# Selective scan and mixture of experts on eight cores: order of the B rows, the two first states, the last pair, the fourth split and the last sum

### What is the reference?

```
xr, z = split(x @ W_in.T)
xs = silu(conv(xr) + conv_b)
dt_r, b, c = split(xs @ W_x.T)                    # 64, 16, 16
dt = softplus(dt_r @ W_dt.T + b_dt);  a = -exp(A_log)
h_t = exp(dt_t * a) * h_{t-1} + (dt_t * xs_t) * b_t      # per channel and state
y_t = sum_s h_t[s] * c_t[s] + D * xs_t
x = layernorm(x + (y * silu(z)) @ W_out.T)
w = softmax over the two best experts of x @ Wr + br
x = layernorm(x + sum_e w_e * (gelu(x @ W1_e + b1_e) @ W2_e + b2_e))
```

### What does the change do?

- The copy of the warm B rows out of the projection's bank comes first on VectorE; `fold` and `turn_pick` go behind the sums of `dt`. The turn of the B rows (`bw_bank`) on TensorE moves behind the start sums, and `skip_in(0)` goes behind the first states.
- Of states 0 and 1, first both late halves are made, then both early halves, each state with a bank of its own; the copies into `b_warm` and one of the zeroings come ahead of the last early half.
- TensorE's warm-up has two products in place of three.
- The last pair's product with C, and the gate of both chunks, are done in halves, with sums and projection in halves behind them; `gate_y(0)` goes into the middle of scan 8; `residual(1)` goes behind `sum_pair(15)`.
- In chunk 1 four experts are split ahead of the first weighing in place of three, and the first layer runs one expert further ahead from the second expert on.
- GpSimd adds x1 (both its parts, turned) and expert 6 to the total; TensorE's last sum has two addends in place of four.

```diff
@@ GpSimd
+            def add_x1():
+                pool.wait_ge(y_taken, 1)
+                pool.wait_ge(x1t_lo_done, CHUNKS)
+                for k, part in enumerate((x1t_hi, x1t_lo)):
+                    if k > 0:
+                        pool.wait_ge(ffn_added, TERMS + k)
+                    pool.tensor_tensor(total[1][:], total[1][:], part[1][:].bitcast(F32), ALU.add).then_inc(ffn_added, 1)
...
             add_term(8)
+            add_x1()
             add_expert(1)
             add_expert(2)
             power(ln2_step, LN, ln2_pow, vareps2, rstd2)
-            for e in range(3, NE - 2):
+            for e in range(3, NE - 1):
                 add_expert(e)
@@ ScalarE
-            for s in range(BY_DVE):
-                for k, half in enumerate((LATE, EARLY)):
+            for k, half in enumerate((LATE, EARLY)):
+                for s in range(BY_DVE):
                     act.wait_ge(later_ready, k + 1)
-                    act.wait_ge(*((f_dve, 2 * (s - 1) + k + 1) if s > 0 else (dt_m_ready, k + 1)))
-                    act.activation(warm_decay[k], later_bank[:, half], ACT.Exp, scale=a_neg[:, s:s + 1]).then_inc(e_ready, 1)
+                    act.wait_ge(*((f_dve, s + 1) if k > 0 else (dt_m_ready, s + 1)))
+                    act.activation(warm_decay[s], later_bank[:, half], ACT.Exp, scale=a_neg[:, s:s + 1]).then_inc(e_ready, 1)
@@ VectorE
             conv_taps(3)
-            dve.wait_ge(mats_loaded, 16)
-            dve.tensor_tensor(fold[:], ident[:, 0:Q], ident[:, Q:P], ALU.add).then_inc(picks_set, 1)
-            dve.tensor_reduce(turn_pick[:], ...)
+            def states_cleared():
+                dve.wait_ge(b_warm_ready, 1)
+                dve.wait_ge(b_warm_cleared, 1)
+                for j in range(2):
+                    ins = dve.tensor_copy(b_warm[:, :, j::2, j], bw_bank[:, :, j::2])
+                ins.then_inc(warm_copied, 1)
+                dve.wait_ge(warm_copied, 2)
+                dve.memset(h0_rows_bank[0], 0.0).then_inc(h0_cleared[0], 1)
...
             dve.tensor_tensor(dt_after[:, 0], dt_after[:, 1], dt_w[:, 1], ALU.add).then_inc(late_summed, 1)
+            dve.wait_ge(mats_loaded, 16)
+            dve.tensor_tensor(fold[:], ident[:, 0:Q], ident[:, Q:P], ALU.add).then_inc(picks_set, 1)
+            dve.tensor_reduce(turn_pick[:], ...)
...
-            for s in range(BY_DVE):
-                for k, half in enumerate((LATE, EARLY)):
-                    dve.wait_ge(e_ready, 2 * s + k + 1)
-                    dve.tensor_tensor(ef[s][:, half], warm_decay[k], u_w[:, half], ALU.mult).then_inc(f_dve, 1)
+            for k, half in enumerate((LATE, EARLY)):
+                for s in range(BY_DVE):
+                    if k + s == BY_DVE:
+                        states_cleared()
+                    dve.wait_ge(e_ready, BY_DVE * k + s + 1)
+                    dve.tensor_tensor(ef[s][:, half], warm_decay[s], u_w[:, half], ALU.mult).then_inc(f_dve, 1)
...
                 for g in range(DG):
+                    if n == NP and g == 2:
+                        gate_y(0)
                     ins = dve.tensor_tensor_scan(h[n % RING][:, g], ...)
...
+                if n == PAIRS - 1:
+                    for i in range(DH):
+                        two = slice(2 * i, 2 * i + 2)
+                        rows = c_rows.unsqueeze(1).to_broadcast([P, 2, TC])
+                        dve.tensor_tensor(hc[n % RING][:, two], h[n % RING][:, two], rows, ALU.mult).then_inc(*((hc_done, 1) if i else (hc_half, 1)))
+                    return
...
-                dve.tensor_tensor(gated_y[:], ysum_bank.rearrange("p (h t) -> p h t", h=DH), gate[:, :, tokens(c)],
-                                  ALU.mult).then_inc(gated, 1)
+                for i in range(DH):
+                    dve.tensor_tensor(gated_y[:, i], ysum_bank[:, i * TC:(i + 1) * TC], gate[:, i, tokens(c)],
+                                      ALU.mult).then_inc(*((gated, 1) if i else (gated_half, 1)))
...
-            for e in range(FFN_AHEAD):
+            for e in range(EXPERTS_HELD):
                 split_hidden(e)
             for e in range(NE):
                 weigh(e)
-                if e + FFN_AHEAD < NE:
-                    split_hidden(e + FFN_AHEAD)
+                if e + EXPERTS_HELD < NE:
+                    split_hidden(e + EXPERTS_HELD)
@@ TensorE
-            for _ in range(3):
+            for _ in range(2):
                 pe.matmul(banks[7], warmup[:, 0:P], warmup[:, 0:512], start=True, stop=True)
...
             steps_of_warm(0).then_inc(v_w_ready, 1)
-            for t in range(TILES):
-                ins = pe.matmul(bw_bank[:, t, :], b_warm_rows[:, t * P:(t + 1) * P], ident[RK:RK + NS, RK:RK + NS], start=True, stop=True)
-            ins.then_inc(b_warm_ready, 1)
...
             def out_projection(c):
-                pe.wait_ge(gated, c + 1)
-                for t in range(NT):
-                    for i in range(DH):
+                for i in range(DH):
+                    pe.wait_ge(*((gated, c + 1) if i else (gated_half, c + 1)))
+                    for t in range(NT):
...
             def sum_turn():
+                pe.wait_ge(ffn_added, TERMS + NE)
                 for t in range(NT):
                     w = slice(t * P, (t + 1) * P)
-                    pe.matmul(sum_bank[:, w], ident, x1[:, NT + t, :], start=(t == 0), stop=False)
-                pe.wait_ge(y_taken, NE - 1)
-                for t in range(NT):
-                    w = slice(t * P, (t + 1) * P)
-                    pe.matmul(sum_bank[:, w], weighted[(NE - 2) % 2][:, w], ident, start=False, stop=False)
-                pe.wait_ge(ffn_added, TERMS + NE - 3)
-                for t in range(NT):
-                    w = slice(t * P, (t + 1) * P)
-                    pe.matmul(sum_bank[:, w], total[1][:, w], ident, start=False, stop=False)
+                    pe.matmul(sum_bank[:, w], total[1][:, w], ident, start=(t == 0), stop=False)
...
-            skip_in(0)
             rows_of_b(0)
+            for t in range(TILES):
+                ins = pe.matmul(bw_bank[:, t, :], ...)
+            ins.then_inc(b_warm_ready, 1)
             start_state(0)
             start_state(1)
             turn_states(0)
             rows_for(0)
+            skip_in(0)
...
+            sum_pair(15)
             residual(1)
-            sum_pair(15)
             out_projection(1)
...
-            for e in range(NE):
+            second_layer(1, 0)
+            first_layer(1, FFN_AHEAD)
+            for e in range(1, NE):
                 second_layer(1, e)
-                if e + FFN_AHEAD < NE:
-                    first_layer(1, e + FFN_AHEAD)
+                if e == 1:
+                    first_layer(1, FFN_AHEAD + 1)
+                if e + FFN_AHEAD + 1 < NE:
+                    first_layer(1, e + FFN_AHEAD + 1)
             sum_turn()
```

More of the change, by code:

```diff
@@ L214, in mamba_moe_half @@
             sem("warmup_set"), sem("dve_set"), sem("pool_set"), sem("wr_split"), sem("select_set"), sem("picks_set"),
-            sem("d_diag_ready"), sem("h0_cleared"))
+            sem("d_diag_ready"), [sem(f"h0_cleared{i}") for i in range(2)])
         xr_ready, conv_begun, conv_step = sem("xr_ready"), sem("conv_begun"), sem("conv_step")
@@ L230, in mamba_moe_half @@
         drive_done, scan_done, hc_done, hc_summed = sem("drive_done"), sem("scan_done"), sem("hc_done"), sem("hc_summed")
+        hc_half, gated_half = sem("hc_half"), sem("gated_half")
         h0_copied, b_warm_cleared = sem("h0_copied"), sem("b_warm_cleared")
@@ L434, in add_term @@
                 pool.tensor_tensor(total[0][:], total[0][:], weighted[m % 2][:], ALU.add).then_inc(ffn_added, 1)
+            def add_x1():
[5 more added lines that the diff above has]
+                    pool.tensor_tensor(total[1][:], total[1][:], part[1][:].bitcast(F32), ALU.add).then_inc(ffn_added, 1)
             def add_expert(e):
                 pool.wait_ge(y_taken, e + 1)
-                if e > 1:
-                    pool.wait_ge(ffn_added, TERMS + e - 1)
+                pool.wait_ge(ffn_added, TERMS + e + 1)
                 pool.tensor_tensor(total[1][:], total[1][:], weighted[e % 2][:], ALU.add).then_inc(ffn_added, 1)
@@ L712, in _ @@
             conv_taps(3)
-            dve.wait_ge(mats_loaded, 16)
-            dve.tensor_tensor(fold[:], ident[:, 0:Q], ident[:, Q:P], ALU.add).then_inc(picks_set, 1)
-            dve.tensor_reduce(turn_pick[:], ident.rearrange("p (t r) -> p r t", t=TILES)[:, 0:2, :], AX_X, ALU.add).then_inc(picks_set, 1)
             def u_of_warm(k, half):
@@ L728, in _ @@
             dve.tensor_tensor(dt_after[:, 1], dt_w[:, TILES - 2], dt_w[:, TILES - 1], ALU.add).then_inc(late_summed, 1)
[L729 to L733, removed]
             dve.wait_ge(bc_rounded, 1)
@@ L738, in _ @@
             dve.tensor_tensor(dt_after[:, 0], dt_after[:, 1], dt_w[:, 1], ALU.add).then_inc(late_summed, 1)
+            dve.wait_ge(mats_loaded, 16)
```

(27 more changed lines are left out.)

### Where does the old version spend its time?

One profiled execution on the slowest core, in us unless ns is written; L12 is line 12 of the kernel. 1 busy time (PEld: TensorE's weight loads), 2 busy tenths in 40 slices (PEclk: granted clock), 3 DMA queues, 4 the chain that ended last, 5 costly groups with the idle time before them and its releaser, 6 DMA issues.

```text
span 168.5 us, 2735 instructions; the slowest of 8 cores (165.7 to 168.5 us)
## 1 busy us (share of the span) xinstructions
PE 140.8 (84%) x970; PEld 96.5 (57%) x970; DVE 134.5 (80%) x230; ACT 98.1 (58%) x183; POOL 84.1 (50%) x66
## 2 busy tenths in 40 slices
PE   5996499965799677985979999999998888999780
PEld 2333257520353334433739778777786778999670
DVE  5079747569989999999799999999993389499932
ACT  3098615498997996185484962545541288676300
POOL 3849801759999999994033542616210330013211
PEclk9999968795558997558585999999999999999999
DMA  4600001999960000000000000000000000720101
GB/s 116 192 0 0 0 0 29 202 189 286 329 280 4 0 0 4 0 0 0 0 0 4 2 0 2 4 0 0 0 2 0 4 0 2 200 54 0 31 4 31
DMA packets 4268, 8.30 MB, mean 49 GB/s; under 512 B 589, under 2 KB 2718, under 8 KB 4126
## 3 DMA queue, kind: packets, MB, share of 16 engines
q1 hardware_dynamic: 4110, 8.08, 17.4%
q10 hardware_dynamic: 144, 0.05, 0.1%
HBM read 6.54 MB, written 0.27 MB: 40 GB/s over the span
## 4 chain that ended last, share of the span: by engine, by line
DVE 42%; PE 20%; issue 16%; ACT 8%; POOL 7%; DMA 4%; DVEq 1%; POOLq 0%; ACTq 0%
DVE h L778 16%; DVE AB L763 7%; POOL ef L414 6%; PE bank L953 3%; PE bank L1039 3%; DMA weight<-route_scratch 3%; DVE hc L788 2%; DVE weight L703 2%; PE AB L1180 2%; ACT ef L551 2%; DVE fold L714 2%; DVE hidden_lo L883 2%; DVE hidden_hi L886 2%; PE bank L977 2%; DVE xs_m L703 1%
## 5 line engine op out<-in xcount | busy, mean ns | idle before, releaser
L778 DVE TENSOR_TENSOR_SCAN h<-abar,carry,AB 128x256 f32<-128x256 f32 x60 | 39.9, 728 | 2.3 <-ACT carry L578 1.9
L414 POOL TENSOR_TENSOR ef<-ef,u_w 128x1024 f32<-128x1024 f32 x14 | 32.5, 2393 | 2.8 <-ACT ef L551 2.8
L1039 PE MATMUL bank<-hc,fold 128*64 128x256 f32 x128 | 21.6, 468 | 4.0 <-DVE hc L788 3.8
L788 DVE TENSOR_TENSOR hc<-h,AB 128x1024 f32<-128x1024 f32 x16 | 19.5, 1221 | 1.5 <-PE AB L1046 0.9
L763 DVE TENSOR_TENSOR AB<-u_both,AB 128x1024 f32<-128x1024 f32 x16 | 19.6, 1223 | 0.0
L561 ACT ACTIVATE abar<-dt_both,a_neg 128x1024 f32<-128x1024 f32 x15 | 16.9, 1147 | 2.3 <-DVE h L778 2.3
L1120 PE MATMUL C<-x1t_hi,w_lo 128*128 128x256 f32 x48 | 15.3, 318 | 0.7 <-DVE hidden_lo L888 0.3
L551 ACT ACTIVATE ef<-C,a_neg 128x1024 f32<-128x1024 f32 x14 | 15.7, 1128 | 0.0
L1039 PEld LDWEIGHTS bank<-hc,fold 128*64 128x64 f32 x128 | 9.5, 163 | 10.3 <-DVE hc L788 5.4
L434 POOL TENSOR_TENSOR total<-total,weighted 128x256 f32<-128x256 f32 x8 | 5.9, 737 | 16.5 <-ACT weighted L641 16.4
L664 ACT ACTIVATE hidden<-C,vec 128x256 f32<-128x256 f32 x32 | 12.6, 475 | 2.5 <-PE C L1124 2.2
(11 more groups left out here) (208 smaller groups left out, 340.6 us busy)
## 6 DMA issues: line engine op xcount, KB each, us to landing
hidden<-in_w SPq DMA_DIRECT2D x4, 512.0 KB, 7.9
w<-in_w SPq DMA_DIRECT2D x1, 2048.0 KB, 14.6
weight<-route_scratch SPq DMA_DIRECT2D x4, 256.0 KB, 5.8
dt_both<-h SPq DMA_DIRECT2D x6, 128.0 KB, 2.4
x_sb<-in_x_t SPq DMA_DIRECT2D x2, 256.0 KB, 3.8
u_both<-u_both SPq DMA_DIRECT2D x4, 128.0 KB, 5.8
mats<-in_mats SPq DMA_DIRECT2D x1, 384.0 KB, 5.5
w_in<-in_w_in SPq DMA_DIRECT2D x2, 128.0 KB, 3.8
```

Source lines behind the costliest of these rows:

```text
L414: pool.tensor_tensor(ef[s % EF_RING][:], ef[s % EF_RING][:], u_w[:], ALU.mult).then_inc(f_pool, 1)
L778: ins = dve.tensor_tensor_scan(h[n % RING][:, g], abar_of[n][:, g], drive[:, g], carry[c][:, k, g:g + 1], ALU.mult, ALU.add)
L788: dve.tensor_tensor(hc[n % RING][:], h[n % RING][:], over_groups(c_rows), ALU.mult).then_inc(hc_done, 1)
L1039: ins = pe.matmul(ysum_bank[q * Q:(q + 1) * Q, i * TC:(i + 1) * TC], fold[:], hc[n % RING][:, g, :], start=False, stop=(n % NP == NP - 1 a ...
```

### How long did it take before?

| What | Value |
|---|---|
| Time, median of 3 runs (lowest to highest) | 175.87 us (170.2 to 177.99) |
| Time of the profiled execution, its span | 170.28 us, 168.5 us |
| Busy: PE, DVE, ACT, POOL | 84%, 80%, 58%, 50% |
| Chain that ended last: DVE, PE, issue, ACT, POOL | 42%, 20%, 16%, 8%, 7% |
| Of it the scan (L778), drive (L763), `ef` on POOL (L414) | 16%, 7%, 6% |
| Of it the warm-up of PE (L953), `fold` (L714) | 3%, 2% |
| DVE busy: 11 to 20 us, 20 to 23 us, 126 to 130 us | 8.83 of 9, 0.14 of 3, 0.92 of 4 |

### Did it help?

The edit saved 3.7% of the run time.

The changed kernel takes 164.12 us (median of 4 runs, 163.26 to 164.26). Against the kernel before the ratio is 0.9634, 95% interval 0.9578 to 0.9691: 6.2 us less than the 170.2 us of comparable runs of before. (In some runs, above all of the experiments, the TensorE clock of some cores was low; the times compared here are those of runs without that, and where a kernel had none, spans of the undisturbed cores are given.)

A forecast was written before the change was run, and what follows sets the result against it. The prediction took the start chain of `fold` beside `select`, B-row copy and main projection to bind; about 5 us there plus later terms summed to 7 us off 170.28, 163 us, with likeliest median 164.5 us, range 160.0 to 170.5.

The forecast's parts named there:

- The main cause: At the start, VectorE's `fold` beside GpSimd's `select` delays the B rows' copy; moved, the projection starts about 2.3 us earlier.
- The clock: At the main projection, TensorE may keep its higher clock with no gap ahead, worth up to 1.3 us more.
- The turn of the B rows and the late halves first: At the start, moving the turn off TensorE's chain gives 1.0 us; late halves let ScalarE work sooner, 0.7 us.
- The shorter warm-up: At TensorE's start, one product less gives at most 1.7 us; counted 0.5, as input products may begin at half clock.
- Nearly all of the start reaches the end: States, carries and scans follow the start's chain, so nearly all of its about 5 us should reach the end.
- The gate inside scan 8: Placing a gate inside scan 8 was estimated to give 0.3 us.
- The last pair in halves: Behind the last scan, halves with the residual behind cut into a 1.83 us wait before the gate: 1.0 us.
- The fourth split: In chunk 1's experts, it fills VectorE's 2.30 us wait for weights, but later splits wait: 0.3 us.
- The last sum: At TensorE's last sum, two addends fewer at about 0.45 us each, only their tail exposed: 0.6 us.
- The way to slower: Copy held by `select`, input products and start at half clock (3.5 us), GpSimd's sums delaying VectorE: 176 us; slower chance 0.02.

### Why was the prediction right, and where its terms were off?

**The main cause.** The kernel before lost time at its start to a collision. VectorE's `fold`, 64 elements of each partition with both inputs in SBUF, started 0.2 us behind GpSimd's `select` and took 3.47 us, to the end of `select`. The copy of the B rows stood behind it, and TensorE's main projection behind the copy. With only `fold` moved out of the way, in the kernel before, the time fell from 170.05 us (mean of 169.70 and 170.39) to 164.92, which is 5.1 of the 6.2 us of the whole change; with only `select` put behind `fold`, `fold` took 0.22 us. With `fold` put back into the changed kernel, the time was 168.17 us against 164.1; that is, by their spans (166.3 us, clock 0.85), the time of cores whose TensorE clock stayed low, and where the clock recovered the held `fold` cost only 1.4 us of a core's span. The rest of the 6.2 us was won behind the last scan: with only `fold` moved, the scan of pair 15, the last, started at 116.34 us in the median of the cores, and with the whole change at 116.34 us too (before: 121.60). The prediction named this collision as the bound and expected that the copy, which reads PSUM, would run beside GpSimd. It did: it started at 14.81 us while `select` ran from 14.47 to 18.08 us.

The Trainium skill, "SBUF — State Buffer", section "SBUF: two separate sides", says that VectorE operations with two SBUF inputs and GpSimd operations that read SBUF exclude each other for a whole instruction, whichever starts first. By that rule the order of the two starts decides, and the trace agrees to a tenth of a microsecond: `fold` 0.10 us ahead of `select` took 0.23 us, `fold` 0.22 us behind it took 3.47 us, on two cores of one execution.

**The clock: right in kind, too small in size.** The prediction gave up to 1.3 us for TensorE keeping its higher clock without the gap ahead of the projection. That is the projection itself (3.04 against 1.88 us) and little more. But in the kernel before the low clock (1.2 GHz, half level) lasted on: the granted clock was 0.50 from 21 to 23 us, 0.82 to 27 us and 0.60 to 31 us, and slowed the start sums too. From the start of the projection to GpSimd's first product for its states (`ef`) the slowest core of the kernel before took 15.5 us (20.28 to 35.79); with TensorE kept busy by products of zeros during the same wait core 0 took 12.1 us (20.69 to 32.82), at full clock throughout. So of the 5.6 us that the moved `fold` brought at the first scan, about 2.2 us are the wait (projection at 18.13 in place of 20.28 us) and about 3.4 us the clock; at the end of the kernel the products of zeros alone gave 2.4 us. The size differs by core: two of the eight cores of the kernel before took 13.6 and 13.8 us for the stretch that took the others 15.4 to 15.5. The Trainium skill, "TensorE: Matmul & The Clock Gate", section "What's actually happening", has the clock follow how busy TensorE has been of late; these two traces agree, as the kernels differ in the products of zeros only.

**The turn of the B rows and the late halves first: smaller than forecast.** Taking the turn off TensorE's chain was counted at 1.0 us, and making the late halves of the first two states first at 0.7. From the projection to the first `ef` product the changed kernel took 11.3 us on both core 0 and core 5, the kernel with only `fold` moved 12.1 us on core 0: 0.7 us for both parts together, and for the moved `skip_in(0)` with them. The trace has the turn, the zeroing and the copies into `b_warm` ahead of the first states instead (24.57 to 27.53 us); that they took the rest back was not tried alone.

**The shorter warm-up: larger at the start, not seen at the end.** For two warm-up products in place of three 0.5 us were counted, as the input products might begin at half clock. They did begin so, at 5.55 us in place of 7.25, and took 4.18 us in place of 3.65; the first convolution step still came 1.2 us earlier on the slowest cores (8.01 against 9.18 us), 0.8 us in the median of the cores. It was not tried alone, but the scan of pair 15 came no earlier than with only `fold` moved.

**Nearly all of the start reaches the end: the step that failed.** The prediction had states, carries and scans follow the chain of the start. On the slowest cores the first `ef` product came 7.8 us earlier, the first scan 6.7 us, the scan of pair 7 only 5.7 us. In the median of the cores the changed kernel was 1.1 us ahead of the kernel with only `fold` moved at the first scan, 0.4 us at the scan of pair 7 and 0.0 us at that of pair 9 (82.87 and 82.88 us): all that the parts beside `fold` had gained was lost again. One loss stands out. TensorE made the first two states in 1.89 us at half clock, behind a wait of 1.70 us (1.2 us where `skip_in(0)`, the D term of chunk 0, still stood ahead of it), as `skip_in(0)` had been moved away. With only `skip_in(0)` put back into the changed kernel, one core made them in 1.14 us and started its first scan 1.3 us earlier, another did not; but the spans of the 14 cores whose clock was not low were 159.0 us in the median, against 160.9 us in the changed kernel. So the turn, the late halves and the warm-up may have been worth up to some 1.8 us at the end, an estimate from these spans, and the moved `skip_in(0)` took it back; of its effect on the time of the slowest core there is no measurement. The total held because this loss and the larger gain of the clock nearly cancelled: 5.7 us stood at pair 7 where 5 had been forecast for the start. That is luck, not a right sum.

**The gate inside scan 8: gain expected, none in the median.** 0.3 us were counted. VectorE's wait before the gate (0.92 us) went, but waits of 0.55 us for the projection and 0.80 us for ScalarE's rounding of x1 came. From the scan of pair 7 to that of pair 9 the slowest core took 14.1 us against 13.6; the eight cores took 13.5 to 14.6 us, 14.0 in the median, and with only `fold` moved 13.6 us each. The gate was not put back alone.

**The last pair in halves: right.** 1.0 us was forecast for the path from the last scan to the norm, with the last pair's product and gate in halves and the residual behind its sum. From the scan of pair 15 (122.11 and 116.85 us) to the statistics (129.81 and 123.40) it took 7.70 us before and 6.55 after: 1.15 us, and within 0.02 us of that on all eight cores of each.

**The fourth split: 0.3 us forecast, none measured.** With four experts of chunk 1 split ahead in place of three, VectorE no longer waits 2.30 us for the weights, but the next splits then wait for ScalarE, and the first weighing stands behind the fourth split. From the statistics to the last weighing it took 32.1 us before and 32.3 after, and undoing this part alone left the time at 163.05 us.

**The last sum: right.** 0.6 us was forecast for two addends in place of four; from the last weighing to the norm's statistics it took 1.79 us before and 1.29 after, 0.5 us less.

**The way to slower.** The prediction's way to 176 us was a copy held by `select`, input products and start at half clock for 3.5 us, and VectorE delayed by GpSimd's added sums. The copy was not held, the input products took 0.5 us more, and the last stage became shorter.

The sum of 7 us off the profiled execution met 6.2 us in the times (6.7 us in the spans), in part by luck, since the terms that were too large and the one that was too small nearly made up for each other.

### What carries over to other kernels?

Look for a small VectorE instruction whose duration fits its neighbour on GpSimd and not its own size; when both its inputs are in SBUF, move it away from GpSimd's long instruction, or start it first, and test with one wait added. Price a TensorE wait together with what it does to the granted clock of the stretch behind it: products of zeros put into the wait tell the two apart. When work is moved off TensorE's path, check that it did not fill the wait that kept the clock up for the next stage: here `skip_in(0)` put back made the cores' spans 1.8 us shorter. And run the part of a change that you believe in by itself: here it gave 5.1 of 6.2 us, and the other parts ahead of the last scan cancelled among themselves.

### What did the runs show of the hardware that was not expected?

- The same instruction stream fell into three kinds on the cores of one execution: with `fold` back in the changed kernel, `fold` took 0.23 us (span 160.5 us), or 3.47 us with a soon recovered clock (161.9 us), or 3.47 us with a granted clock of 0.51 from 21 to 31 us (166.6 us). A difference of 0.3 us in the order of two starts stood between the first kind and the third, which ended 6 us apart.
- A wait of 2.3 us ahead of the projection on TensorE was followed by half clock; with the wait filled, the clock stayed full from 21 to 31 us (1.00 against 0.67).
- In both kernels the clock is at half level for much of the stretch of carries, and in the kernel before it stayed there though TensorE was busy 3.02 of 5 us and then 4.85 of 5 us (the changed kernel: 4.15 and 5.00). Core 0 of the kernel before (stretch in us, its length, busy us of PE, PEld, DVE, ACT and POOL, then the granted clock, DMA share, GB/s):

```profile
40.00:45.00 5.00, 3.02 (x32) 1.15 (x32) 4.74 (x7) 4.42 (x8) 5.00 (x3) 0.50 1.04 329
45.00:50.00 5.00, 4.85 (x42) 2.35 (x46) 4.09 (x5) 4.84 (x8) 5.00 (x4) 0.50 0.84 330
```
